# Chunk products of the transformed weight moved behind their low parts, with stores from ScalarE and loads in two transfers

## The chip, the core and the metric

The kernel runs on one core of one Trainium2 chip. Its engines run side by side, each through its own list in order, and meet through semaphores: TensorE (PE in the profile), VectorE (DVE), ScalarE (ACT), GpSimd (POOL) and SyncE (SP), which in this kernel issues every DMA. The metric is the time of one execution on the device in microseconds (us), lower is better.

## The reference

One block with adaptive layer norm: linear attention, then a gated FFN whose hidden vector goes through a Walsh-Hadamard transform (`fwht`). Shapes: batch 4, sequence 512, width 512, hidden 2048, 16 heads of 32; everything in float32.

```python
mod = (silu(c) @ wmod).reshape(4, 6, 1, -1)
sa, ca, ga, sb, cb, gb = (mod[:, i] for i in range(6))   # ga, gb: magnitude at least 0.25
h  = layernorm(x) * (1 + ca) + sa
q, k, v = (heads(h @ w.T + bias) for ...)
qp, kp = elu(q) + 1, elu(k) + 1
attn = (qp @ (kp.T @ v)) / (qp . sum(kp) + EPS)
x  = x + ga * (attn @ o_w.T + o_b)
h  = layernorm(x) * (1 + cb) + sb
hidden = fwht(silu(h @ W1.T) * (h @ W3.T))
x  = x + gb * (hidden @ W2.T)
```

The kernel does not transform `hidden`. The transform is symmetric, so it is applied to `W2` instead, once, ahead of the FFN.

## The kernel before

Precision: every float32 product is made of three matmuls of 128x512, on a high part (`_hi`, type float32r) and a low part (`_lo`, what the high part lacks); `three` (L545) issues them at L547, L548 and L549. So each operand is first split: ScalarE or VectorE writes a value `val`, ScalarE copies it to `_hi` (`to_hi`, L859), GpSimd subtracts to get `_lo` (L1508).

Stages: a prologue; then attention for batches b = 0 to 3 (loop at L734 on TensorE, and a loop of the same steps on each engine), up to about 300 us; then the FFN, up to the end. Within a batch TensorE runs: the normaliser of the batch before (for b >= 1), four k tiles, four v tiles with the attention products of the batch before between them (`attend`, L623), q tiles 0 and 1, the key-value products (`key_values`, L636), q tiles 2 and 3, then four o tiles (output projection of the batch before) with the transposes of the next batch's normalised input between them (two behind o0, two behind o1, L587). In batch 3 the normaliser stands between o0 and o1. A projection tile is 12 matmuls into one of two banks `pj`; the transposes and the chunk products share the two banks `tr`.

The chunks: `W2` is transposed and transformed in eight chunks of 64 of its 512 rows. Chunk n goes through: load into `c_raw` (SyncE, `load_chunk`, L399: four transfers of 32 partitions), transpose into `c_tr` (VectorE, `chunk_transpose`, L1139), high part `c_hi` (ScalarE, L917), low part `c_lo` (VectorE, L1146), product with the Hadamard matrix `had_r` (TensorE, `hadamard`, L660, four matmuls), scaling out of the two `tr` banks back into `c_tr` (ScalarE, `chunk_out`, L921), store to the DRAM scratch `w2t_dram` (SyncE, `store_chunk`, L406). There is one buffer of each kind, so the transpose of chunk n + 1 waits for the store of chunk n. `chunk_at(b, j)` is chunk 3(b-1)+j: batches 1 and 2 take three chunks each, batch 3 two. The products stand behind k0 (j = 0), behind v2 (j = 1) and behind q3 (j = 2).

The order on each engine is written out by hand, with each wait. Of the steps that matter here: on ScalarE `feature_exp` (L873; lin, neg and exp of a k or q tile), `to_hi`, the high part `st_hi` of the key-value state (L1017), and `modulate` (L861), which empties the transposes; on VectorE `feature` (L1163, writes `val`), `st_lo` (L1360), the residual (L1222), the reciprocal (L1179).

Of the kernel before, what the change touches and what calls it, by code (L numbers as in the profile page):

```python
# [26 lines left out]
P = 128  # L27
# [20 lines left out]
def build(nc, x, q_w, q_b, k_w, k_b, v_w, v_b, o_w, o_b, W1, W2, W3, c, wmod, out):  # L48
# [5 lines left out]
    with ctx:  # L54
# [95 lines left out]
        c_lo = put("c_lo", [P, NBLK, DC], F32R, r_c + 3 * CB)  # L150
        ident = new("ident", [P, P])
# [128 lines left out]
        for b in range(NB):  # L280
            for t in range(TT):
                use(pj_at, ("k", b, t))
                use(exp_at, ("k", b, t))
                if t >= 1:
                    use_split(("k", b, t - 1), dve_at)
                if t == 0 and b >= 1:
                    use_chunk(chunk_at(b, 0))
            if b >= 1:
                use_split(("a", b - 1, 0), dve_at)
            use_split(("k", b, TT - 1), dve_at)  # L290
            for t in range(TT):
                use(pj_at, ("v", b, t))
                if t >= 1 and b >= 1:
                    use_split(("a", b - 1, t), dve_at)
                if t == 2 and b >= 1:
                    use_chunk(chunk_at(b, 1))
            for t in range(TT):
                use(pj_at, ("q", b, t))
                use(exp_at, ("q", b, t))
                use_split(("q", b, t), dve_at)  # L300
            if b >= 1:
                use_chunk(chunk_at(b, 2))
# [83 lines left out]
        def _(sp):  # L386
# [89 lines left out]
            for b in range(NB):  # L476
                if b >= 1:
                    store_chunk(chunk_at(b, 0))
# [6 lines left out]
                if b >= 1:  # L485
                    if b < NB - 1:
                        load_chunk(chunk_at(b, 2))
                    store_chunk(chunk_at(b, 1))
# [8 lines left out]
                if 1 <= b < NB - 1:  # L497
                    load_chunk(chunk_at(b + 1, 0))
                    store_chunk(chunk_at(b, 2))
# [4 lines left out]
                if b == 0:  # L504
                    load_chunk(chunk_at(1, 1))
                    sp.wait_ge(wmx_used, 4)
                    sp.wait_ge(col_ps, 1)
                    sp.wait_ge(st_g, 16)
                    load_ga(0)
                    load_ga(1)  # L510
                for t in range(TT):
                    if b >= 1:
                        store_x1(b - 1, t)
                    if t >= 1:
                        load_xt(b, t - 1)
                    if t == 2 and 1 <= b < NB - 1:
                        load_chunk(chunk_at(b + 1, 1))
# [26 lines left out]
        def _(pe):  # L544
# [189 lines left out]
            for b in range(NB):  # L734
                if b >= 1:
                    normaliser(b - 1)
                for t in range(TT):
                    project_tile("k", b, t)
                    if t == 0 and b >= 1:
                        hadamard(chunk_at(b, 0))  # L740
# [13 lines left out]
                for t in range(TT):  # L754
                    project_tile("v", b, t)
                    if t == 2 and b >= 1:
                        hadamard(chunk_at(b, 1))
# [94 lines left out]
        def _(act):  # L852
# [76 lines left out]

# [41 lines left out]
            for b in range(NB):  # L971
                if b >= 1:
                    normaliser_epsilon(b - 1)
                for t in range(TT):
# [10 lines left out]
                    if t == 0 and b >= 1:  # L985
                        chunk_out(chunk_at(b, 0))
                    if t >= 1:
                        to_hi(("k", b, t - 1))
                if b >= 1:
                    inverse_out(b - 1, 0)  # L990
                for t in range(TT):
# [4 lines left out]
                    if t == 1 and b >= 1:  # L996
                        chunk_to_hi(chunk_at(b, 1))
# [9 lines left out]
                    if t == 2 and b >= 1:  # L1007
                        chunk_out(chunk_at(b, 1))
                for t in range(TT):
# [3 lines left out]
                    if t == 2 and b >= 1 and chunk_at(b, 2) is not None:  # L1013
                        chunk_to_hi(chunk_at(b, 2))
# [4 lines left out]
                if b >= 1 and chunk_at(b, 2) is not None:  # L1019
                    chunk_out(chunk_at(b, 2))  # L1020
                if b + 1 < NB:
# [8 lines left out]
                    chunk_to_hi(chunk_at(b + 1, 0))  # L1030
# [52 lines left out]
        def _(dve):  # L1083
# [222 lines left out]
            for b in range(NB):  # L1306
                if b >= 1:
                    inverse(b - 1)
                for t in range(TT):
# [11 lines left out]
                    if b >= 1 and t == 1:  # L1321
                        inverse_lo(b - 1)
                if b == 0:
# [4 lines left out]
                if b >= 1:  # L1328
                    chunk_transpose(chunk_at(b, 1))
                for t in range(TT):  # L1330
# [7 lines left out]
                    if t == 1 and b >= 1:  # L1338
                        chunk_to_lo(chunk_at(b, 1))
# [5 lines left out]
                for t in range(TT):  # L1345
# [4 lines left out]
                    if t == 1:  # L1350
                        mean_variance(n)
                    if t == 2:
                        if b >= 1 and chunk_at(b, 2) is not None:
                            chunk_transpose(chunk_at(b, 2))
# [3 lines left out]
                    if t == 3:  # L1358
                        dve.wait_ge(st_hi_done, b + 1)
                        nc.vector.tensor_tensor(st_lo[:, :], st32[:, :], st_hi[:, :].bitcast(F32), ALU.subtract).then_inc(st_split, 1)  # L1360
                        if b >= 1 and chunk_at(b, 2) is not None:
                            chunk_to_lo(chunk_at(b, 2))
# [3 lines left out]
                for t in range(TT):  # L1366
                    if b == 0:
                        for kt in range(2 * t, min(2 * t + 2, KT)):
                            weight_transpose(OW, kt)
                    if b >= 1:  # L1370
# [11 lines left out]
                    if t == 2:  # L1382
                        if b < NB - 1:
                            chunk_transpose(chunk_at(b + 1, 0))
                        else:
                            attention(b, 0)
                    if t == 3 and b < NB - 1:
                        chunk_to_lo(chunk_at(b + 1, 0))
# [238 lines left out]
```

## Time and profile before

| | us |
|---|---|
| median of 3 runs | 859.9 (859.71 to 860.02) |
| the profiled execution | 859.45 |
| its span in the profile | 857.70 |
| TensorE busy in the span | 810.6 (95%) |
| VectorE, ScalarE, GpSimd busy | 422.5, 282.1, 371.1 |

The profile shows one execution. TensorE's busy time counts matmuls that overlap, so what it loses is read from its idle time, from the distance between starts, and from the granted clock. That clock has two levels, 2.4 GHz (1.00 in the profile) and 1.2 GHz (0.50); a stretch between shows a mixture.

### The profile page before, as it was taken

Reading aid. Unit: us, or ns where it says so; the run is one execution under the profiler, and the core shown is the slowest. Engines: PE = TensorE matmul, PEld = TensorE weight load, DVE = VectorE, ACT = ScalarE, POOL = GpSimd, SP = SyncE. Lnnn points to the kernel's source line nnn. Section 1 sums busy time; section 2 is a strip of 40 time slices with the busy share of each in tenths; the row PEclk is TensorE's granted clock in tenths of the full one; section 3 lists DMA queues with packets and bytes.
Section 4 is the critical chain, followed back from the end, with each engine's and each line's share of the span. In section 5 each row is a group of like instructions: output and inputs, shape, how many; then the busy total and the mean of one; then the engine's idle time right before and its main releaser. Section 6 shows DMA issues by size and latency. Waiting matters only on the chain.

```text
span 857.7 us, 10700 instructions
## 1 busy us (share of the span) xinstructions
PE 810.6 (95%) x3609; PEld 646.1 (75%) x3609; DVE 422.5 (49%) x652; ACT 282.1 (33%) x453; POOL 371.1 (43%) x288
## 2 busy tenths in 40 slices
PE   6896998998999799999999999999999999999997
PEld 3673676776777578778888888888888888888885
DVE  5777455656657747534434434334334434433333
ACT  3646546455456335412212212122112112211111
POOL 4336224634736656654325324423522532442232
PEclk9998998999999999999999999999999999999999
DMA  8855312621454255111101101100200200000112
GB/s 239 182 133 171 100 50 55 197 55 50 147 135 124 99 158 130 24 34 24 26 25 26 24 26 23 27 24 13 36 21 10 42 0 24 0 0 1 49 55 93
DMA packets 134907, 56.86 MB, mean 66 GB/s; under 512 B 113484, under 2 KB 115536, under 8 KB 134872
## 3 DMA queue, kind: packets, MB, share of 16 engines
q1 hardware_dynamic: 134872, 56.42, 25.3%
q8 instruction: 19, 0.31, 0.1%
q14 instruction: 16, 0.13, 0.0%
HBM read 43.79 MB, written 12.60 MB: 66 GB/s over the span
## 4 chain that ended last, share of the span: by engine, by line
PE 80%; DVE 8%; ACT 4%; issue 3%; POOL 2%; DMA 2%; SPq 1%; POOLq 0%; DVEq 0%; ACTq 0%
PE bank L547 25%; PE bank L549 25%; PE bank L548 25%; PE bank L655 1%; DVE c_tr L1143 1%; DMA w_hadamard_scratch<-c_tr 1%; DVE c_lo L1148 1%; DMA gb_bc<-g_scratch 1%; PE bank L668 1%; PE bank L587 1%; POOL h_lo L1508 1%; ACT val L869 1%; DVE val L1194 1%; POOL f_lo L1492 1%; DMA xa<-_attn_hidden_states_dram 1%
## 5 line engine op out<-in xcount | busy, mean ns | idle before, releaser
L380 POOL TENSOR_TENSOR x1res<-x1res,ot 128x512 f32<-128x512 f32 x126 | 163.0, 1294 | 204.5 <-DVE ot L1419 193.9
L547 PE MATMUL bank<-h_hi,f_hi 128*128 128x512 f32 x512 | 201.6, 394 | 2.3 <-POOL h_lo L1508 1.3
L549 PE MATMUL bank<-h_hi,f_lo 128*128 128x512 f32 x512 | 200.9, 392 | 0.0
L548 PE MATMUL bank<-h_lo,f_hi 128*128 128x512 f32 x512 | 200.7, 392 | 0.0
L1419 DVE TENSOR_TENSOR ot<-bank,gb_bc 128x512 f32<-128x512 f32 x128 | 87.9, 691 | 97.2 <-POOL x1res L380 59.8
L1433 DVE TENSOR_TENSOR hid<-bank,gate 128x512 f32<-128x512 f32 x64 | 44.2, 691 | 168.7 <-PE bank L549 162.7
L1054 ACT ACTIVATE gate<-bank 128x512 f32<-128x512 f32 x64 | 38.2, 597 | 237.0 <-PE bank L549 237.0
L547 PEld LDWEIGHTS bank<-h_hi,f_hi 128*128 128x128 f32 x512 | 96.1, 188 | 25.5 <-POOL h_lo L1508 2.5
L549 PEld LDWEIGHTS bank<-h_hi,f_lo 128*128 128x128 f32 x512 | 96.1, 188 | 21.7
L548 PEld LDWEIGHTS bank<-h_lo,f_hi 128*128 128x128 f32 x512 | 96.2, 188 | 21.4
L1059 ACT ACTIVATE hd_hi<-hid 128x512 fp32r<-128x512 f32 x64 | 40.5, 632 | 186.3 <-DVE hid L1433 186.3
L547 PE MATMUL bank<-f_hi,hd_hi 128*128 128x512 f32 x256 | 100.1, 391 | 1.1 <-DVE hd_lo L1435 1.1
L549 PE MATMUL bank<-f_hi,hd_lo 128*128 128x512 f32 x256 | 99.8, 390 | 0.0
L548 PE MATMUL bank<-f_lo,hd_hi 128*128 128x512 f32 x256 | 99.7, 389 | 0.0
L1492 POOL TENSOR_TENSOR f_lo<-ftr,f_hi 128x1024 fp32r<-128x1024 f32 x15 | 36.0, 2400 | 106.7 <-ACT f_hi L936 106.7
L1435 DVE TENSOR_TENSOR hd_lo<-hid,hd_hi 128x512 fp32r<-128x512 f32 x64 | 46.0, 719 | 44.7 <-ACT hd_hi L1059 44.7
L547 PEld LDWEIGHTS bank<-f_hi,hd_hi 128*128 128x128 f32 x256 | 48.1, 188 | 11.6 <-DVE hd_lo L1435 1.6
L548 PEld LDWEIGHTS bank<-f_lo,hd_hi 128*128 128x128 f32 x256 | 48.1, 188 | 10.1
L549 PEld LDWEIGHTS bank<-f_hi,hd_lo 128*128 128x128 f32 x256 | 48.1, 188 | 10.2
L547 PE MATMUL bank<-w_hi,h_hi 128*128 128x512 f32 x128 | 51.8, 404 | 4.0 <-DVE w_lo L1137 2.2
L548 PE MATMUL bank<-w_lo,h_hi 128*128 128x512 f32 x128 | 51.2, 400 | 0.0
L549 PE MATMUL bank<-w_hi,h_lo 128*128 128x512 f32 x128 | 51.2, 400 | 0.0
(175 smaller groups left out, 1176.4 us busy)
## 6 DMA issues: line engine op xcount, KB each, us to landing
fraw<-in_L_ffn_W_dram SPq DMA_DIRECT2D x256, 32.0 KB, 1.9
wmx<-in_L_wmod_dram SPq DMA_DIRECT2D x4, 1024.0 KB, 5.1
c_raw<-in_L_ffn_W_dram SPq DMA_DIRECT2D x32, 128.0 KB, 2.9
xt<-_attn_hidden_states_dram SPq DMA_DIRECT2D x16, 256.0 KB, 3.0
w_hadamard_scratch<-c_tr SPq DMA_DIRECT2D x8, 512.0 KB, 4.1
x_scratch<-xt SPq DMA_DIRECT2D x16, 256.0 KB, 2.4
f2raw<-w_hadamard_scratch SPq DMA_DIRECT2D x8, 512.0 KB, 3.7
x1res<-x_scratch SPq DMA_DIRECT2D x4, 1024.0 KB, 6.8
```

The lines of the kernel that those rows point to most:

```text
L380: eng.tensor_tensor(xr, xr, ot[:, t % 2, :], ALU.add).then_inc(added, 1)
L547: nc.tensor.matmul(o, l_hi, r_hi, start=first, stop=False)
L548: nc.tensor.matmul(o, l_hi, r_lo, start=False, stop=False)
L549: return nc.tensor.matmul(o, l_lo, r_hi, start=False, stop=last)
L587: mm = nc.tensor.transpose(tr[tr_at[key] % 2][:, t * P:(t + 1) * P], src[:, t, kt * P:(kt + 1) * P], ident[:, :])
L655: mm = nc.tensor.matmul(o[:, 0:VG], kp_hi[:, t, ds_], v[:, t, g, :], start=first, stop=last)
L1054: nc.scalar.activation(gate32[:, :], gate_ps[:, :], ACT.Silu).then_inc(gate_used, 1)
L1059: nc.scalar.activation(hd_hi[:, i, :], hid32[:, :], ACT.Copy).then_inc(hid_hi, 1)
L1419: nc.vector.tensor_tensor(ot[:, t % 2, :], out_ps[t][:, :], gb_bc[:, b, :], ALU.mult).then_inc(contrib, 1)
L1433: nc.vector.tensor_tensor(hid32[:, :], up_ps[:, :], gate32[:, :], ALU.mult).then_inc(up_used, 1)
L1435: nc.vector.tensor_tensor(hd_lo[:, i, :], hid32[:, :], hd_hi[:, i, :].bitcast(F32), ALU.subtract).then_inc(hid_lo, 1)
L1492: nc.gpsimd.tensor_tensor((f1_lo, f3_lo)[which][par][:, :, :], ftr[:, :, :], (f1_hi, f3_hi)[which][par][:, :, :].bitcast(F32), ALU.subtrac ...
```

## The change

1. The steps of a chunk are spread out. The product of j = 0 now stands behind v1, that of j = 1 behind the key-value products, that of j = 2 behind k0 of the next batch; the other engines' steps on the chunk move with it, each into a place one or more tiles ahead of the product.
2. `chunk_out` writes to a new name, `c_out`, on the bytes of `c_hi`, and ScalarE itself issues the store. So the next chunk's transpose no longer waits for the store, but the next `c_hi` does (`st_chunk`).
3. A chunk is loaded by two transfers over 128 partitions in place of four over 32.

```diff
+        c_out = put("c_out", [P, NBLK, DC], F32, r_c + 2 * CB)
...
             def load_chunk(n):
                 if n >= 1:
                     sp.wait_ge(chunk_tr, n)
-                for q in range(NQ):
-                    src = W2[n * DC:(n + 1) * DC, q * D:(q + 1) * D].rearrange("(v j) i -> j v i", j=Q32)
-                    sp.dma_start(c_raw[Q32 * q:Q32 * q + Q32, :, :], src).then_inc(ld_chunk, 16)
-
-            def store_chunk(n):
-                sp.wait_ge(chunk_evac, 2 * (n + 1))
-                sp.dma_start(w2t_dram[:, :, n * DC:(n + 1) * DC], c_tr[:, :, :]).then_inc(st_chunk, 16)
+                for v in range(DC // Q32):
+                    r0 = n * DC + v * Q32
+                    src = W2[r0:r0 + Q32, :].rearrange("j (q i) -> q j i", i=D)
+                    sp.dma_start(c_raw[:, v, :], src).then_inc(ld_chunk, 16)
...
                     project_tile("k", b, t)
-                    if t == 0 and b >= 1:
-                        hadamard(chunk_at(b, 0))
+                    if t == 0 and b >= 2:
+                        hadamard(chunk_at(b - 1, 2))
...
                     project_tile("v", b, t)
-                    if t == 2 and b >= 1:
-                        hadamard(chunk_at(b, 1))
+                    if t == 1 and b >= 1:
+                        hadamard(chunk_at(b, 0))
...
                 key_values(b)
+                if b >= 1:
+                    hadamard(chunk_at(b, 1))
                 for t in range(2, TT):
                     project_tile("q", b, t)
-                if b >= 1 and chunk_at(b, 2) is not None:
-                    hadamard(chunk_at(b, 2))
...
             def chunk_to_hi(n):
                 act.wait_ge(chunk_tr, n + 1)
+                if n >= 1:
+                    act.wait_ge(st_chunk, 16 * n)
                 nc.scalar.activation(c_hi[:, :, :], c_tr[:, :, :], ACT.Copy).then_inc(chunk_hi, 1)
...
-                    nc.scalar.activation(c_tr[:, i * NBLK // 2:(i + 1) * NBLK // 2, :],
+                    nc.scalar.activation(c_out[:, i * NBLK // 2:(i + 1) * NBLK // 2, :],
                                          tr[tr_at[key] % 2][:, :].rearrange("p (b d) -> p b d", d=DC),
                                          ACT.Copy, scale=float(HID) ** -0.5).then_inc(chunk_evac, 1)
+                act.wait_ge(chunk_evac, 2 * n + 2)
+                nc.scalar.dma_start(w2t_dram[:, :, n * DC:(n + 1) * DC], c_out[:, :, :]).then_inc(st_chunk, 16)
...
             def chunk_transpose(n):
-                dve.wait_ge(ld_chunk, 16 * NQ * (n + 1))
-                if n >= 1:
-                    dve.wait_ge(st_chunk, 16 * n)
+                dve.wait_ge(ld_chunk, 16 * (DC // Q32) * (n + 1))
```

Where the moved steps stand now. VectorE: transpose of j = 0 behind `inverse_lo` in the k tiles, its low part behind the last k feature; transpose of j = 1 in v tile 2, its low part in q tile 1; transpose of j = 2 behind `st_lo` in q tile 3, its low part ahead of the last residual. ScalarE: `c_hi` of j = 0 at the end of k tile 3, of j = 1 in q tile 0, of j = 2 behind `modulate`; `chunk_out` with its store in v tile 2 (j = 0), in q tile 2 ahead of `st_hi` (j = 1), in k tile 1 of the next batch (j = 2). SyncE loads chunk j = 0 behind the first `store_x1` of the o tiles, j = 1 at the head of a batch, j = 2 next; in batch 3 it waits for the last store ahead of `load_f2(0)`, as before.

ScalarE in the last q tiles of batch 2, before (`qp_hi` is the high part of a q tile, lin, neg, neg the three steps of `feature_exp`, `val` with `modc` the first step of `modulate`):

```order
L859 ACTIVATE qp_hi<-val 128x512 [waits val_dve]
L919 ACTIVATE c_hi<-c_tr 128x1024 [waits chunk_tr]
L1017 ACTIVATE st_hi<-st_89 128x576 [waits st_ready]
L885 ACTIVATE lin<-bank,qb_col 128x512 [waits pj_full,val_dve]
L886 ACTIVATE neg<-bank,qb_neg 128x512
L888 ACTIVATE neg<-neg 128x512 [waits relu_ready]
L859 ACTIVATE qp_hi<-val 128x512 [waits val_dve] x2
L926 ACTIVATE c_tr<-bank 128x512 [waits tr_full] x2
L869 ACTIVATE val<-bank,modc 128x512 [waits split_lo,tr_full]
```

The same place on ScalarE now:

```order
L852 ACTIVATE qp_hi<-val 128x512 [waits val_dve]
L921 ACTIVATE c_out<-bank 128x512 [waits tr_full] x2
L925 DMA w_hadamard_scratch<-c_out 2048x1x64 [waits chunk_evac]
L1016 ACTIVATE st_hi<-st_89 128x576 [waits st_ready]
L878 ACTIVATE lin<-bank,qb_col 128x512 [waits pj_full,val_dve]
L879 ACTIVATE neg<-bank,qb_neg 128x512
L881 ACTIVATE neg<-neg 128x512 [waits relu_ready]
L852 ACTIVATE qp_hi<-val 128x512 [waits val_dve] x2
L862 ACTIVATE val<-bank,modc 128x512 [waits split_lo,tr_full]
```

One `c_hi` ahead of `st_hi` has become two `c_out` and a store; the two copies out of the banks that stood ahead of `modulate` are gone from there.

VectorE at the same place of batch 2, before:

```order
L1170 SCALAR_TENSOR_TENSOR val<-lin,neg 128x512 [waits split_lo,q_lin,exp_ready]
L1360 TENSOR_TENSOR st_lo<-st_89,st_hi 128x576 [waits st_hi_done]
L1148 TENSOR_TENSOR c_lo<-c_tr,c_hi 128x1024 [waits chunk_hi]
L1170 SCALAR_TENSOR_TENSOR val<-lin,neg 128x512 [waits split_lo,q_lin,exp_ready]
L1231 TENSOR_TENSOR ot<-bank,ga_bc 128x512 [waits x1_ready,pj_full,ld_ga1]
```

And now:

```order
L1166 SCALAR_TENSOR_TENSOR val<-lin,neg 128x512 [waits split_lo,q_lin,exp_ready]
L1357 TENSOR_TENSOR st_lo<-st_89,st_hi 128x576 [waits st_hi_done]
L1139 STREAM_TRANSPOSE c_tr<-c_raw 128x1024 [waits ld_chunk]
L1166 SCALAR_TENSOR_TENSOR val<-lin,neg 128x512 [waits split_lo,q_lin,exp_ready]
L1227 TENSOR_TENSOR ot<-bank,ga_bc 128x512 [waits x1_ready,pj_full,ld_ga1]
```

Between `st_lo` and the value of the last q tile there stands a transpose in place of a low part, and the transpose no longer waits for a store.

## Rows read from the trace of the kernel before

**Rows 1.** Waits by engine, longest in total: us, times, longest us.

```profile
PE bank L668 <- DVE c_lo L1148: 16.7, 6, 4.0
```

**Rows 2.** Timeline of TensorE: start, us, engine, line, operation; in brackets the idle before it.

```profile
83.63 0.50 PE L668 MATMUL bank<-c_hi,had_r 128*128 128x512 f32 x1 [3.99 <-DVE c_lo L1148]
113.46 0.50 PE L668 MATMUL bank<-c_hi,had_r 128*128 128x512 f32 x1 [2.03 <-DVE c_lo L1148]
180.51 0.50 PE L668 MATMUL bank<-c_hi,had_r 128*128 128x512 f32 x1 [1.34 <-DVE c_lo L1148]
```

**Rows 3.** Stretches: length, busy PE, PEld, DVE, ACT, POOL (instructions), clock, DMA share, GB/s.

```profile
83.60:88.10 4.50, 4.47 (x13) 3.52 (x14) 3.78 (x2) 0.66 (x2) 0.00 (x0) 0.62 0.56 156
113.40:118.00 4.60, 4.54 (x20) 3.77 (x21) 1.39 (x3) 2.12 (x5) 1.38 (x2) 1.00 0.00 0
136.90:142.50 5.60, 5.58 (x13) 4.41 (x14) 1.65 (x1) 1.60 (x3) 3.62 (x3) 0.50 0.18 42
204.00:207.50 3.50, 3.46 (x8) 2.79 (x9) 1.66 (x1) 1.60 (x3) 2.21 (x2) 0.51 0.00 0
71.00:75.00 4.00, 3.68 (x10) 0.68 (x9) 1.34 (x3) 3.94 (x8) 3.56 (x4) 0.58 0.86 288
```

**Rows 4.** The chunk buffer's instructions: duration ns min/median/max, first and last start; then landing.

```profile
L926 ACT ACTIVATE c_tr<-bank x16: 577/588/608, 88.6 to 249.7; 128x512 f32<-128x512 f32 x16
L1143 DVE STREAM_TRANSPOSE c_tr<-c_raw x8: 1889/1974/2015, 79.3 to 238.8; 128x1024 f32<-128x1024 f32 x8
L919 ACT ACTIVATE c_hi<-c_tr x8: 1040/1046/1063, 81.3 to 242.6; 128x1024 fp32r<-128x1024 f32 x8
L1148 DVE TENSOR_TENSOR c_lo<-c_tr,c_hi x8: 1209/1216/1627, 82.4 to 245.3; 128x1024 fp32r<-128x1024 f32 x8
L408 SPq DMA_DIRECT2D w_hadamard_scratch<-c_tr x8: 539/546/645, 98.5 to 250.4; - x8
...
DMA to landing us min/median/max: 4.0/4.1/7.1
```

**Rows 5.** Timeline of ScalarE, q and o tiles of batch 2.

```profile
197.42 0.69 ACT L885 ACTIVATE lin<-bank,qb_col 128x512 f32<-128x512 f32 x1 [4.02 <-PE bank L549]
...
199.78 1.04 ACT L919 ACTIVATE c_hi<-c_tr 128x1024 fp32r<-128x1024 f32 x1
200.72 0.67 ACT L1017 ACTIVATE st_hi<-st 128x576 fp32r<-128x576 f32 x1
...
203.11 0.61 ACT L859 ACTIVATE qp_hi<-val 128x512 fp32r<-128x512 f32 x1
...
210.05 0.78 ACT L869 ACTIVATE val<-bank,modc 128x512 f32<-128x512 f32 x1 [2.76 <-PE bank L587]
210.86 0.63 ACT L859 ACTIVATE h_hi<-val 128x512 fp32r<-128x512 f32 x1
```

**Rows 6.** Timeline of VectorE: end of batch 0, start of batch 1, q tile 3 of batch 2.

```profile
77.74 1.67 DVE L1244 SCALAR_TENSOR_TENSOR gr<-gr,gs 4x512 f32<-4x512 f32 x1
...
83.50 3.34 DVE L1184 RECIPROCAL inv<-bank 16x512 f32<-16x512 f32 x1
...
201.42 1.43 DVE L1360 TENSOR_TENSOR st_lo<-st,st_hi 128x576 fp32r<-128x576 f32 x1 [0.32 <-ACT st_hi L1017]
```

**Rows 7.** Timeline of TensorE: transposes in batch 0, then in batch 2 with the next matmul.

```profile
69.37 0.63 PE L587 MATMUL bank<-ident,xa 128*128 128x128 f32 x4 [2.54 <-ACT val L869]
...
209.42 1.04 PE L587 MATMUL bank<-ident,xa 128*128 128x128 f32 x8
210.21 0.48 PE L547 MATMUL bank<-w_hi,at_hi 128*128 128x512 f32 x1
```

**Rows 8.** Timeline of GpSimd, the last two q tiles of batch 3.

```profile
268.95 2.54 POOL L1508 TENSOR_TENSOR qp_lo<-val,qp_hi 128x512 fp32r<-128x512 f32 x2 [1.61 <-ACT qp_hi L859]
```

**Rows 9.** Timeline of SyncE's issues: a chunk store and the issue behind it.

```profile
166.33 0.55 SPq L408 DMA_DIRECT2D w_hadamard_scratch<-c_tr  x1
166.92 2.34 SPq L426 DMA_DIRECT2D ga_bc<-g_scratch  x1
```

More of the change, by code:

```diff
@@ L301, in build @@
             if b >= 1:
-                use_chunk(chunk_at(b, 2))
+                use_chunk(chunk_at(b, 1))
             for t in range(TT):
@@ L477, in _ @@
                 if b >= 1:
-                    store_chunk(chunk_at(b, 0))
+                    load_chunk(chunk_at(b, 1))
                 if b >= 2:
@@ L515, in _ @@
                         load_xt(b, t - 1)
-                    if t == 2 and 1 <= b < NB - 1:
-                        load_chunk(chunk_at(b + 1, 1))
+                    if t == 0 and 1 <= b < NB - 1:
+                        load_chunk(chunk_at(b + 1, 0))
                 load_xt(b, TT - 1)
@@ L738, in _ @@
                     project_tile("k", b, t)
-                    if t == 0 and b >= 1:
-                        hadamard(chunk_at(b, 0))
+                    if t == 0 and b >= 2:
+                        hadamard(chunk_at(b - 1, 2))
                     if t == 1 and b == 1:
@@ L755, in _ @@
                     project_tile("v", b, t)
-                    if t == 2 and b >= 1:
-                        hadamard(chunk_at(b, 1))
+                    if t == 1 and b >= 1:
+                        hadamard(chunk_at(b, 0))
                     if t < TT - 1 and b >= 1:
@@ L984, in _ @@
                         weight_to_hi(VW, t)
-                    if t == 0 and b >= 1:
-                        chunk_out(chunk_at(b, 0))
+                    if t == 1 and b >= 2:
+                        chunk_out(chunk_at(b - 1, 2))
                     if t >= 1:
                         to_hi(("k", b, t - 1))
+                    if t == 3 and b >= 1:
+                        chunk_to_hi(chunk_at(b, 0))
                 if b >= 1:
@@ L995, in _ @@
                         to_hi(("k", b, TT - 1))
-                    if t == 1 and b >= 1:
-                        chunk_to_hi(chunk_at(b, 1))
                     if b == 0 and t == 2:
@@ L1007, in _ @@
                     if t == 2 and b >= 1:
-                        chunk_out(chunk_at(b, 1))
+                        chunk_out(chunk_at(b, 0))
                 for t in range(TT):
@@ L1012, in _ @@
                         to_hi(("q", b, t - 1))
-                    if t == 2 and b >= 1 and chunk_at(b, 2) is not None:
-                        chunk_to_hi(chunk_at(b, 2))
+                    if t == 0 and b >= 1:
+                        chunk_to_hi(chunk_at(b, 1))
+                    if t == 2 and b >= 1:
+                        chunk_out(chunk_at(b, 1))
                     if t == 2:
@@ L1018, in _ @@
                 to_hi(("q", b, TT - 1))
-                if b >= 1 and chunk_at(b, 2) is not None:
-                    chunk_out(chunk_at(b, 2))
                 if b + 1 < NB:
@@ L1029, in _ @@
                             weight_to_hi(OW, kt)
-                    chunk_to_hi(chunk_at(b + 1, 0))
+                    if b >= 1:
+                        chunk_to_hi(chunk_at(b, 2))
             act.wait_ge(mod_ready, 4)
@@ L1322, in _ @@
                         inverse_lo(b - 1)
+                        chunk_transpose(chunk_at(b, 0))
                 if b == 0:
@@ L1328, in _ @@
                 if b >= 1:
-                    chunk_transpose(chunk_at(b, 1))
+                    chunk_to_lo(chunk_at(b, 0))
                 for t in range(TT):
@@ L1337, in _ @@
                             attention(b - 1, t + 1)
-                    if t == 1 and b >= 1:
-                        chunk_to_lo(chunk_at(b, 1))
+                    if t == 2 and b >= 1:
+                        chunk_transpose(chunk_at(b, 1))
                     if t == 3 and b == 0:
@@ L1350, in _ @@
                     if t == 1:
+                        if b >= 1:
+                            chunk_to_lo(chunk_at(b, 1))
                         mean_variance(n)
                     if t == 2:
-                        if b >= 1 and chunk_at(b, 2) is not None:
-                            chunk_transpose(chunk_at(b, 2))
                         key_value_state(b)
@@ L1369, in _ @@
                             weight_transpose(OW, kt)
+                    if t == 3 and 1 <= b < NB - 1:
+                        chunk_to_lo(chunk_at(b, 2))
                     if b >= 1:
@@ L1381, in _ @@
                         gate(1, kv_bank[0][0:NB, :], 5)
[L1382 to L1388, printed above, removed]
+                    if t == 2 and b == NB - 1:
+                        attention(b, 0)
             for g in range(1, KT):
```

11 lines of the change are left out of this document (3 added, 8 removed).

## The prediction, made before the changed kernel had run

> **What bounds the kernel now.** I read the page first: TensorE is busy 95% of the span and most of the chain that ended last, so a change helps only where TensorE stands still or runs slowly. Then the waits by engine: in the attention stages one wait outweighs all others, the chunk product's first matmul for the low part `c_lo`, 16.7 us in six waits [rows 1]. Then TensorE's timeline at that line: the six are three of about 4.0 us (in batch 1 behind k0 and behind q3, in batch 2 behind q3), one of 2.0 and two of 1.34 behind v2 [rows 2]. The cause is the row of steps transpose, `c_hi`, `c_lo`, of 2.0, 1.0 and 1.2 us, which ends just where the product stands [rows 4]. Last the stretches behind the waits: behind each wait of 4 us the granted clock is 0.50 to 0.62, and matmuls start about 0.43 us apart; behind the wait of 2.0 us it is 1.00, with 20 starts in 4.6 us, 0.23 each [rows 3].
>
> **What the change takes away.** The waits, 16.7 us. The slow stretches: 13 starts in 4.5 us, 13 in 5.6 and 8 in 3.5 [rows 3], against 0.23 each, so 1.5 + 2.6 + 1.7 = 5.8 us. Together **22.5 us**. All of it is on the path, as nothing else ran on TensorE then. The product's four matmuls are only moved. The two loads in place of four save SyncE issues, and loads of chunks hold nobody up (no row of the waits names them), so they count as nothing; the cover is several tiles between a chunk's load and its transpose. Each place where a new step of the chunk lands has to be gone through, since TensorE now comes earlier to everything behind it.
>
> **Batches 1 and 2, transposes behind o1.** This is the largest cost. Let Q be the end of q2 on TensorE; the first ScalarE step on it starts at Q + 0.3 (197.42, so Q = 197.12) [rows 5]. Before, `c_hi` came at Q + 2.66 and `st_hi` at Q + 3.60. Now two `c_out` (0.59 each, about 0.95 as a pair), the wait for their own end (0.15) and the store's issue stand ahead of `st_hi`. No row has an issue on ScalarE; SyncE's rows for this very transfer are 0.54 to 0.65 [rows 4]; the same list has an issue of 2.34 right behind a store [rows 9]. I take 0.55, the row of the same transfer, and keep 0 and 2.34 as ends. Together 1.7, so `st_hi` starts at Q + 4.35. `st_lo` starts 0.7 behind it and takes 1.4 [rows 5, 6]: Q + 6.4. Then the transpose, 2.0 [rows 4]: Q + 8.4, the value of q3 0.7: Q + 9.1, its high part 0.55: Q + 9.65, the first `modulate` 0.8 [rows 5]: Q + 10.45. TensorE meanwhile: q3, o0, o1 of 12 matmuls at 0.23 (2.77 each) and eight transposes (0.8) [rows 7]: Q + 9.1. The transposes behind o1 need the two `tr` banks that `modulate` empties. The first waits 1.35; the second value comes 0.54 + 0.78 later [rows 5], at Q + 11.8, and waits another 1. Together **2.4 us in each of two batches, 4.8**. Before, `modulate` waited 2.76 us for TensorE there [rows 5], since TensorE had waited 4 at the product: the wait changes sides, in part.
>
> **The clock behind these waits.** The same pattern stands in batch 0: a wait of 2.54 us between transposes [rows 7], and 0.58 of the clock in the stretch behind [rows 3]. The wait of 2.03 between full tiles left it at 1.00. Mine are 2.4 us in two pieces around transposes, nearer to the first. I count one slow stretch of 1.7 us (the shortest of those above) in each batch: **3.4**, with ends 0 and 5.2.
>
> **Batch 3, normaliser.** It stands behind o0, and needs the low parts of q2 and q3. Before, GpSimd made them at 268.95 to 271.5 [rows 8], just in time. In batch 3 the two `c_out` and the store are wholly new ahead of `st_hi`, 1.7 us; the product has moved behind the key-value products, so TensorE too comes 0.9 later than if it had not. Low part of q2: Q + 7.35 + 1.27, of q3: 1.27 more, Q + 9.9. TensorE is at the third group at Q + 2.77 + 2.77 + 0.8 + 1.4 = Q + 7.75 and waits 0.9, at the fourth another 0.6. **1.5 us**.
>
> **Batch 1, k tiles.** VectorE's gate steps end at 79.4, and the reciprocal of 3.34 us [rows 6] now follows at once; before, TensorE stood at the product then. Its key bias, ScalarE's steps on k0 and k1 and the two copies `mrx` (0.55 to 1.2 each) end at about 87.9; TensorE, without the 4 us wait and the product, comes to their columns at 86.8 and waits for the first only: **0.6**.
>
> **k and v tiles of batches 2 and 3.** GpSimd's ten steps of 1.27 [rows 8] from the low part of q3 on hold the last residual, then come the reciprocal and the bias of k0, at about Q + 27.0; TensorE starts k2 there at Q + 27.0, or 1.7 later with the slow clock. The low part of j = 0 is ready about when v1 ends, since ScalarE has `c_out`, a store and `c_hi` more in these tiles. That `c_hi` waits for the store of the chunk before, issued some 4.5 us ahead, with a landing of 4.0 to 7.1 [rows 4]. I take 0.3 in each: **0.6**; 0 and 2.5 each are the ends.
>
> What is queued behind the stores: on ScalarE `to_hi` of an attention tile and a value copy (v tile 2), `st_hi` (above), `to_hi` of k0 (k tile 1). Waiting for `st_chunk` in q tile 0 costs nothing: the store was issued two tiles earlier. In batch 3 SyncE waits for the last store some 17 us later than before, and loads of the FFN follow; the f2raw they bring is needed by ScalarE about 4 us after it can land, the others 5 us or more after: nothing, or up to 2 if these margins are wrong. Past 300 us nothing is touched.
>
> **Sum.** 22.5 - 4.8 - 3.4 - 1.5 - 0.6 - 0.6 = 11.6. From the profiled execution's 859.45 that is 847.85; it lies 0.45 below the median of the runs, so from 859.9: **848.3 us**.
>
> **Two rules beside it.** A chunk store with other transfers in flight landed in 7.1 us, alone in 4.0 [rows 4]. The Trainium skill, DMA: Bandwidth & Descriptors, section Issuing engines are not separate DMA queues, says why a second issuer doesn't help there: transfers started by any engine run on the same 16 engines and interleave, and only the sequencer's issue time is saved. By it the late landings stay, which is the third rival below. And SyncE took 2.34 us to issue right behind a store [rows 9]. Perfetto Trace Analysis in the Trainium skill, section DMA Instruction — HWDGE, says that an issuing engine waits for a lock on the descriptor generator, which two engines share, and holds until its descriptors are made; by that, ScalarE's issue could be long wherever SyncE issues too, which is the fourth and fifth rival.
>
> **Rivals.**
> 1. Forecast: waits go, smaller ones come behind o1 and in batch 3. 848.3, within about 844 to 852. 0.63.
> 2. The new waits stay short, the clock stays full (ScalarE's issue costs nearly nothing, so 0.55 less at each, and less still where VectorE's transpose is early): 22.5 less some 4, 841. For it: the busy share of ScalarE is only 33%. Against it: the sum of steps behind q2 leaves no room. 0.10.
> 3. The product still waits, in part: a store with loads beside it lands in 7.1 us, `c_hi` and `c_lo` in the k tiles of batches 2 and 3 come 2.5 late each, 853.3. So would a change that doesn't do what it says. 0.13.
> 4. Each issue on ScalarE holds it 2.34 us, 1.8 more than I take: three times in q tile 2, twice in k tile 1, three times in v tile 2 (there 1.25 of it is covered): 9.0 + 1.7, about 859. No change. 0.06.
> 5. **Slower:** the issue holds ScalarE as long as the transfer runs, 4.1 us: 3.55 more, 5 x 3.55 + 3 x 2.3 = 24.7, so 873. It decides from an issue of about 2.5 us on: 5 x 1.95 + 3 x 0.7 = 11.9, all that was gained. Against it: SyncE's rows for the same transfer. 0.08.
>
> **Range and chances.** Out of the range may stay the fifth and part of the second: 841 to 857. Faster by over 0.2% (1.7 us, about what a measurement of this kernel tells from no change): 0.63 + 0.10 + 0.13 = 0.86; within it 0.06; slower 0.08.
>
> **What would show it.** Right: TensorE's waits for `c_lo` sum to under 2 us; a wait of transposes (L587's line) for `modulate` of 2 to 3 us in batches 1 and 2, a clock near 0.5 for 3 to 4 us behind it; a wait for low parts of q in the normaliser of batch 3; stores on ScalarE's list of about 0.5 us. Wrong: the `c_lo` waits are still there (third rival), a store on ScalarE over 1 us (fourth, fifth), or a transposes' wait under 1 us with the clock at 1.00 (second). A new wait past 283 us, where the last batch's tail and the FFN's first loads stand, would be one that I have at nothing.

## The result, and the profile after

| | us, median | range | ratio to before |
|---|---|---|---|
| before | 859.84 | 859.71 to 860.02 | |
| after | 845.52 | 843.93 to 846.28 | 0.9831 (0.9814 to 0.9848) |

The change takes 14.3 us away, where 11.6 were forecast. The profiled execution of after took 846.28, with a span of 844.6; its span is 13.1 shorter than before's 857.7. It was the slowest of the four executions, so what is read from it below adds up to 13.1 and not to 14.3.

The waits of TensorE in the first 330 us of after (us in total, times, longest us):

```profile
PE bank L580 <- ACT val L862: 6.6, 6, 2.5
...
PE bank L540 <- DVE ot L1227: 2.1, 1, 2.1
PE bank L580 <- DVE xh L1108: 2.1, 1, 2.1
...
PE bank L540 <- DVE lin L1152: 1.6, 2, 0.8
PE bank L540 <- POOL qp_lo L1502: 1.2, 2, 0.8
```

The line of [rows 1] has no successor: the chunk product, now L661, waits for nothing. What is new is small and spread out. All six waits of the first line are for `modulate`: two of batch 0, which before had too, and four behind o1, which are new. TensorE's timeline of after shows the new ones where they stand:

```profile
134.00 0.63 PE L580 MATMUL bank<-ident,xa 128*128 128x128 f32 x4 [1.36 <-ACT val L862]
135.24 0.66 PE L580 MATMUL bank<-ident,xa 128*128 128x128 f32 x4 [0.61 <-ACT val L862]
...
151.77 0.50 PE L540 MATMUL bank<-w_hi,h_hi 128*128 128x512 f32 x1 [0.79 <-DVE lin L1152]
...
256.89 0.40 PE L540 MATMUL bank<-qp_hi,st_hi 128*16 128x512 f32 x1 [0.81 <-POOL qp_lo L1502]
258.14 0.40 PE L540 MATMUL bank<-qp_hi,st_hi 128*16 128x512 f32 x1 [0.38 <-POOL qp_lo L1502]
...
285.34 0.50 PE L540 MATMUL bank<-w_hi,atz_hi 128*128 128x512 f32 x1 [2.12 <-DVE ot L1227]
...
298.59 1.09 PE L580 MATMUL bank<-ident,xh 128*128 128x128 f32 x8 [2.07 <-DVE xh L1108]
```

These are the transposes behind o1 of batch 1 (in batch 2 the pair stands at 196.44 and 197.68, with the same two waits), k2 of batch 2 (in batch 3 at 214.21), two groups of the normaliser of batch 3, and two places in the tail of the attention, of which more below.

The stretches behind o1, and behind the wait of 2.54 us in batch 0 (columns as in [rows 3]):

```profile
134.00:138.00 4.00, 3.39 (x18) 2.76 (x19) 0.00 (x0) 3.88 (x6) 3.92 (x4) 1.00 0.10 37
196.40:200.40 4.00, 3.35 (x18) 2.75 (x19) 0.00 (x0) 3.88 (x6) 3.92 (x4) 1.00 0.01 4
71.00:77.00 6.00, 5.81 (x16) 1.74 (x15) 2.63 (x5) 5.90 (x11) 5.56 (x6) 0.55 0.74 253
```

Behind o1 the clock is full in both batches, against the forecast. In batch 0 it is near half, as in [rows 3], and here for longer.

ScalarE's timeline, q tile 2 of batch 1 (ACTq is its issue of a transfer), and then the rows of `c_out` with the landing:

```profile
123.54 0.69 ACT L878 ACTIVATE lin<-bank,qb_col 128x512 f32<-128x512 f32 x1 [4.89 <-PE bank L542]
...
125.90 1.07 ACT L921 ACTIVATE c_out<-bank 128x512 f32<-128x512 f32 x2
127.00 0.54 ACTq L925 DMA_DIRECT2D w_hadamard_scratch<-c_out  x1
127.58 0.69 ACT L1016 ACTIVATE st_hi<-st 128x576 fp32r<-128x576 f32 x1 [0.62 <-ACT c_out L921]
```

```profile
L925 ACTq DMA_DIRECT2D w_hadamard_scratch<-c_out x8: 542/542/668, 109.5 to 251.9; - x8
...
DMA to landing us min/median/max: 4.1/4.4/4.9
```

`st_hi` starts 4.04 us behind the first step on q2; the forecast's places, Q + 0.3 and Q + 4.35, are 4.05 apart. Ahead of these steps ScalarE stood idle for 4.89 us.

### The profile page after: what moved, and what is told of

Read it like the earlier page. It is cut to its first block, busy times and chain, and to the rows that moved or that the text cites. A ratio compares the mean times of both kernels' runs of the same rounds, so it can differ in the third digit from the quotient of the medians.

```text
span 844.6 us, 10684 instructions
## 1 busy us (share of the span) xinstructions
PE 805.6 (95%) x3609; PEld 641.3 (76%) x3609; DVE 421.4 (50%) x652; ACT 282.4 (33%) x453; POOL 372.2 (44%) x288
## 4 chain that ended last, share of the span: by engine, by line
PE 80%; DVE 5%; POOL 4%; ACT 4%; issue 3%; DMA 2%; SPq 0%; ACTq 0%; POOLq 0%; DVEq 0%
PE bank L540 25%; PE bank L542 25%; PE bank L541 25%; POOL h_lo L1502 2%; PE bank L648 1%; ACT val L862 1%; POOL xt L1519 1%; DMA gb_bc<-g_scratch 1%; PE bank L676 1%; DVE val L1166 1%; DVE inv L1180 1%; DMA wm<-in_L_wmod_dram 1%; POOL f_lo L1486 1%; POOL xt L374 1%; ACT lin L878 0%
## 5 line engine op out<-in xcount | busy, mean ns | idle before, releaser
L540 PEld LDWEIGHTS bank<-f_hi,hd_hi 128*128 128x128 f32 x256 | 48.1, 188 | 11.6 <-DVE hd_lo L1429 1.6
```

The costliest lines, as they stand in the source:

```text
L540: nc.tensor.matmul(o, l_hi, r_hi, start=first, stop=False)
```

## The experiments

Ratios stand to runs of before on the same chip, with their 95% interval.

**The parts of the change apart: the buffer and its transfers, without the order.** Two kernels keep before's order. `cout_alone` writes the results to `c_out`, that is on the bytes of `c_hi` and no longer into `c_tr`, and nothing else; `parts_2_3` adds the stores by ScalarE and the loads in two transfers. The lines that `cout_alone` changes, without the declaration and the store's new source:

```diff
 def chunk_transpose(n):
-    if n >= 1:
-        dve.wait_ge(st_chunk, 16 * n)
 def chunk_to_hi(n):
+    if n >= 1:
+        act.wait_ge(st_chunk, 16 * n)
 def chunk_out(n):
-        nc.scalar.activation(c_tr[...
+        nc.scalar.activation(c_out[...
```

> The order of before, with the two other parts of the change: c_out, stores issued by ScalarE, loads in two transfers. Theory: the gain comes from the order alone. The six waits for c_lo stay at 15 to 18 us, the half clock behind three of them too, and the time is 858 to 862, ratio to before 0.998 to 1.002. Rival: part of the gain comes from the transposes no longer waiting for a store, and from SyncE's freed queue; then the c_lo waits shrink by several us and the time is at most 854.

> The order of before, stores by SyncE, loads in four transfers: only the results go to c_out, and the wait for a store moves from the transpose on VectorE to c_hi on ScalarE. Theory: the 2.5 us that the two parts without the order gained are this alone: in batch 1 the transpose of the second chunk stood 2.38 us for the store of the first, which landed in 7.1 us, and the product behind v2 waited 2.03 for it. That wait goes, the other five stay at 14 to 16 us, and the time is 856.5 to 858. Rival: it needed ScalarE as issuer or the two-transfer loads (a store from SyncE lands late and holds c_hi as it held the transpose); then the wait behind v2 stays above 1 and the time is 859 or more.

`parts_2_3` took 857.32 us, 0.9973 (0.9963 to 0.9983); `cout_alone` 856.23, 0.9953 (0.9940 to 0.9967). My theory had `parts_2_3` at no change, and was wrong on that: it lay 2.7 us below its before. The wait for the store went in `cout_alone` as I then said, and its time came 0.3 us below the range. VectorE in before, where the second chunk of batch 1 is transposed, and TensorE's waits in `cout_alone`:

```profile
105.75 1.95 DVE L1143 STREAM_TRANSPOSE c_tr<-c_raw 128x1024 f32<-128x1024 f32 x1 [2.38 <-DMA w_hadamard_scratch<-c_tr]
```

```profile
PE bank L669 <- DVE c_lo L1149: 14.9, 5, 4.3
```

One of the six waits, that of 2.03 us [rows 2], did not come from the length of the chunk's steps. The transpose stood 2.38 us for a store that landed late, since result and next transpose shared a buffer. In `cout_alone` the slowest store still takes 7.0 us to land, from SyncE and with loads in four transfers; nobody waits for it, and five waits are left. So the other place for the results is the part of this that gains. I did not list it among the parts with a price. The wait is about half of the 4.1 us that `cout_alone` lies below its before. In its profile the half clock behind q3 of batch 1 also lasts shorter, which is worth 1.0 us, and the transposes that wait in batch 0, ahead of all chunk products, come 0.75 us earlier; that these two come from the change is not shown.

**The parts apart: the order, with stores and loads as they were.** `order_alone` is after with stores by SyncE and loads in four transfers. `sync_stores` undoes only the stores, `four_loads` only the loads; `after_again` is after itself, on the same chip as these two. `c_out` stays in all of them, so what the order would gain with the results in `c_tr` was not run. The edit of the stores, without the places in SyncE's list where `store_chunk` is called:

```diff
-                act.wait_ge(chunk_evac, 2 * n + 2)
-                nc.scalar.dma_start(w2t_dram[...], c_out[:, :, :]).then_inc(st_chunk, 16)
+            def store_chunk(n):
+                sp.wait_ge(chunk_evac, 2 * (n + 1))
+                sp.dma_start(w2t_dram[...], c_out[:, :, :]).then_inc(st_chunk, 16)
```

> The order of after, but stores issued by SyncE (each behind its own wait) and chunk loads in four transfers; c_out stays, since a store from c_tr would hold the next transpose. Theory: the order gives the whole gain, and ScalarE saves 0.6 us ahead of st_hi in batches 1 to 3, so that the waits behind o1 are some 0.6 shorter: 843 to 846. Rival: SyncE, which now stands at a store until ScalarE has written c_out, issues chunk loads and later transfers too late, a product or the FFN's first loads wait, and the time is 848 or more.

> The changed kernel once more, beside the three that follow. Theory: the granted clock behind a wait of about 2 us is not settled (in after the 1.36 and 0.61 behind o1 left it at 1.00, in stall_o1 1.45 and 0.61 halved it), so this execution may show a half clock behind o1 in either batch, for 1.7 us lost each; all waits are as in after within 0.1 us, and the time is 844 to 847. Rival: the two waits are just short of what halves the clock, and both batches show 1.00 again.

> After, with the stores issued by SyncE, loads in two transfers as in after. Theory: ScalarE's issue, with the wait for its own copies 0.73 us from c_out to st_hi, is paid behind o1 in batches 1 and 2 and in the normaliser of batch 3, so the first wait behind o1 is 0.63 in place of 1.36, the normaliser's pair 0.4 in place of 1.19, and the time 1.3 to 2.3 us below after_again. Rival: SyncE's queue is late by the wait for the store, chunk loads and the FFN's first loads move, and the time is that of after_again within 0.5 us.

> After, with the chunk loads in four transfers as before. Theory: chunk loads lie far ahead of the transposes that need them, so nothing on TensorE moves and the time is that of after_again within 0.8 us. Rival: four transfers of 32 partitions hold SyncE or the transfers longer, a transpose waits for its load, and the time is over 1 us longer.

| kernel | us, median | ratio |
|---|---|---|
| order_alone | 844.03 | 0.9818 (0.9803 to 0.9834) |
| sync_stores | 843.52 | 0.9810 (0.9792 to 0.9828) |
| after_again | 845.28 | 0.9826 (0.9808 to 0.9845) |
| four_loads | 845.69 | 0.9829 (0.9811 to 0.9847) |

Order and `c_out` together give the whole gain, and a little more than the whole. The loads move nothing: 845.69 against 845.28, with ranges that overlap. The stores by ScalarE cost 1.8 us: `sync_stores` lay at 843.13 to 844.11 and `after_again` at 844.40 to 846.07. The timeline of TensorE in `sync_stores` shows where:

```profile
131.54 0.63 PE L588 MATMUL bank<-ident,xa 128*128 128x128 f32 x4 [0.63 <-ACT val L870]
132.78 0.66 PE L588 MATMUL bank<-ident,xa 128*128 128x128 f32 x4 [0.61 <-ACT val L870]
...
254.48 0.40 PE L548 MATMUL bank<-qp_hi,st_hi 128*16 128x512 f32 x1 [0.37 <-POOL qp_lo L1508]
```

The first wait behind o1 falls from 1.36 to 0.63, that is by 0.73 in each of two batches, and of the normaliser's 0.81 and 0.38 one is left: 1.46 + 0.82 = 2.3 of waits, of which 1.8 reached the end. The 0.73 is an issue of 0.54 and the wait of ScalarE for its own copies: from the start of `c_out` to that of `st_hi` it is 1.68 us in after and 0.95 in `sync_stores`.

**The cause of the new waits.** If copies, store and transpose delay `modulate`, they can be put where ScalarE and VectorE stand idle. `evac_early` moves the first two into ScalarE's 4.89 us ahead of q2; `evac_early_tr_late` also moves the transpose behind the second residual; `three_moves` takes on k2's wait as well; `two_moves_sync` is the second of these with stores by SyncE. The added lines, without those that they replace:

```diff
                 for t in range(TT):
+                    if t == 2 and b >= 1:
+                        chunk_out(chunk_at(b, 1))          # evac_early
                     feature_exp(("q", b, t))
...
                         residual(b - 1, t)
+                    if t == 1 and 1 <= b < NB - 1:
+                        chunk_transpose(chunk_at(b, 2))    # evac_early_tr_late
...
+                    if t == 3 and 1 <= b < NB - 1:
+                        inverse(b)                         # three_moves
                     if b >= 1:
                         residual(b - 1, t)
```

> After, with the two c_out copies and the store of the second chunk moved ahead of q tile 2 on ScalarE, where it stands idle for 4.9 us. Theory: they are what delays st_hi, and through st_lo, the transpose and q3's value the transposes behind o1 (waits of 1.36 and 0.61) and the normaliser of batch 3 (0.81 and 0.38). st_hi starts 1.6 us earlier, the waits behind o1 fall from 1.97 to at most 0.7 in both batches, the normaliser waits less than 0.4; part of it is lost again at k2 (0.79 now), whose key bias hangs on GpSimd's chain, so 841.5 to 844. Rival: TensorE's end of q3 or the transpose on VectorE sets the time of modulate, the waits stay above 1.5 and the time is within 0.1% of after.

> As evac_early, and the transpose of the third chunk moved on VectorE from behind st_lo to behind the second residual, where VectorE stands idle for 7 us. Theory: nothing is left ahead of q3's value, the transposes behind o1 do not wait at all, and what is left is k2's wait for VectorE, up to 2 us, since GpSimd's residuals do not come as much earlier: 840.5 to 843. Rival: the waits go, but all of it is lost again at k2, and the time equals that of evac_early within 0.05%.

> As evac_early_tr_late, and the reciprocal of the normaliser in batches 2 and 3 moved on VectorE ahead of the last residual. Theory: k2 waits (0.52 and 0.49 there) only because the last residual waits for GpSimd's sums (3.9 us of idle time) with reciprocal and key biases queued behind it; with the reciprocal ahead, the bias of k0 comes some 0.7 to 3 us earlier, k2 waits for nothing, and the time is 1.0 below, some 837.1. Rival: k2's bank itself hangs on the last residual or on GpSimd, the wait stays or moves to the next k tile, and the time stays within 0.3 us of evac_early_tr_late's 838.1.

> evac_early_tr_late (copies and store ahead of q tile 2, transpose behind the second residual) with the stores issued by SyncE. Theory: there ScalarE issues the store of the second chunk in 4.9 us of idle time, and those of the others ahead of high parts that are not late, so nothing is left to gain: the time is that of evac_early_tr_late, 838.1, within 0.8 us. Rival: the issue costs 0.7 us wherever it stands, and the time is 1.5 us lower.

| kernel | us, median | ratio |
|---|---|---|
| evac_early | 841.00 | 0.9785 (0.9769 to 0.9801) |
| evac_early_tr_late | 838.14 | 0.9750 (0.9734 to 0.9765) |
| three_moves | 839.37 | 0.9752 (0.9739 to 0.9765) |
| two_moves_sync | 837.57 | 0.9737 (0.9719 to 0.9755) |

All that TensorE still waits for between 120 and 260 us, in `evac_early`, then in `evac_early_tr_late`, then in `three_moves`:

```profile
131.77 0.66 PE L580 MATMUL bank<-ident,xa 128*128 128x128 f32 x4 [0.47 <-ACT val L862]
148.33 0.50 PE L540 MATMUL bank<-w_hi,h_hi 128*128 128x512 f32 x1 [0.77 <-DVE lin L1152]
192.63 0.66 PE L580 MATMUL bank<-ident,xa 128*128 128x128 f32 x4 [0.45 <-ACT val L862]
209.17 0.50 PE L540 MATMUL bank<-w_hi,h_hi 128*128 128x512 f32 x1 [0.78 <-DVE lin L1152]
```

```profile
147.11 0.50 PE L540 MATMUL bank<-w_hi,h_hi 128*128 128x512 f32 x1 [0.52 <-DVE lin L1152]
206.52 0.50 PE L540 MATMUL bank<-w_hi,h_hi 128*128 128x512 f32 x1 [0.49 <-DVE lin L1152]
```

```profile
145.95 0.50 PE L540 MATMUL bank<-w_hi,h_hi 128*128 128x512 f32 x1 [0.88 <-DVE ot L1227]
206.06 0.50 PE L540 MATMUL bank<-w_hi,h_hi 128*128 128x512 f32 x1 [0.88 <-DVE ot L1227]
```

The pair behind o1 falls from 1.97 to 0.47 and then to nothing, and the normaliser's wait is gone already in the first. Both gained somewhat more than I had put down. `three_moves` gained nothing, and its rival was right: with the reciprocal ahead, k2's wait for the key bias goes, but the last residual now stands behind the reciprocal, and k1, the tile ahead of k2, waits 0.88 for its bank. In `evac_early_tr_late` the last residual waits 3.87 us for GpSimd's sums; in `three_moves` it waits for the reciprocal's 3.35 us in place of them. Where ScalarE issues in idle time the issue costs nothing that shows: `two_moves_sync` and `evac_early_tr_late` have overlapping ratios. All four beat before and after; the last three take about 2.5% off before.

**The clock behind a wait.** Two kernels on the base of `evac_early_tr_late`, whose TensorE does not stand still there, put waits of several lengths behind o1 (extra transposes on VectorE) and ahead of a product (extra subtractions). Each ran once, for its profile (845.78 and 851.50 us). The extra lines, without the waits between them:

```diff
+                if 1 <= b < NB - 1:                        # stall_o1
+                    for _ in range(1 + b):
+                        nc.vector.transpose(c_tr[...], c_raw[...])
                 feature(("q", b, TT - 1))
...
+                            for _ in range(b + 2):         # stall_product
+                                nc.vector.tensor_tensor(c_lo[...], c_tr[...], c_tr[...], ALU.subtract)
                             chunk_to_lo(chunk_at(b, 1))
```

> evac_early_tr_late with extra transposes of 2 us on VectorE ahead of q3's value, two in batch 1 and three in batch 2, so that TensorE stands behind o1 for longer than after's 1.36 and 0.61. Waits there of some 2.5 us in batch 1 and 4.5 in batch 2, first and second together. Theory: the length of the standstill decides; behind 2.5 the granted clock stays at 1.00, as behind after's 2.0, and behind 4.5 it is 0.5 to 0.6 for about 3.5 us, as behind the products' waits of 4. Rival (the prediction's step): with transposes around it a wait of 2 to 3 us is enough for the half clock, so it falls in both batches. Second rival: it falls in neither.

> evac_early_tr_late with extra subtractions of 1.2 us on VectorE ahead of the low part of the second chunk, three in batch 1, four in batch 2, five in batch 3 (they leave the results as they are), so that the product behind the key-value products waits some 1.8, 3.0 and 4.2 us. Theory: the granted clock behind it stays at 1.00 behind 1.8, and falls to 0.5 to 0.6 behind 4.2; behind 3.0 either is possible. Rival: it does not fall behind any, since the half clock of before came from something else than the standstill, such as the batch in which it stood.

In `stall_product` the product waited 1.66, 2.92 and 4.17 us. The 4 us behind each wait:

```profile
119.90:123.90 4.00, 4.00 (x18) 3.28 (x19) 3.97 (x17) 1.09 (x2) 2.67 (x2) 1.00 0.23 53
182.90:186.90 4.00, 4.00 (x11) 3.19 (x12) 3.97 (x17) 1.19 (x2) 2.68 (x2) 0.59 0.01 2
248.30:252.30 4.00, 3.95 (x9) 3.15 (x10) 3.97 (x17) 1.19 (x2) 2.68 (x2) 0.50 0.00 0
```

Behind 1.66 the clock stays full; behind 2.92 and 4.17 it falls to the lower of its two levels (0.50 is 1.2 of 2.4 GHz), with 9 to 11 matmuls where 18 had stood, as my theory had it. In `stall_o1` the waits were 1.45 and 0.61 in batch 1, 3.41 and 0.15 in batch 2:

```profile
132.20:136.20 4.00, 3.38 (x15) 2.64 (x16) 1.60 (x1) 3.87 (x6) 3.92 (x4) 0.77 0.19 26
196.80:200.80 4.00, 3.85 (x13) 3.06 (x14) 1.60 (x1) 3.87 (x6) 3.92 (x4) 0.50 0.01 4
```

The waits came out shorter than I had meant. Here the clock fell in both, also behind 1.45 and 0.61, where after's 1.36 and 0.61 had left it full; my theory, that length decides and that up to 2.5 us leave it full, failed. And `four_loads`, with after's waits behind o1 to the hundredth, has the clock at 1.00 in batch 1 and falling in batch 2:

```profile
133.90:137.90 4.00, 3.39 (x18) 2.73 (x19) 0.00 (x0) 3.86 (x6) 3.92 (x4) 1.00 0.22 34
196.40:200.40 4.00, 3.39 (x14) 2.69 (x15) 0.00 (x0) 3.87 (x7) 3.92 (x4) 0.71 0.02 4
```

The tail of the attention, whose steps on TensorE no kernel changes, shows such a case too. There an o tile waits 1.65 to 1.69 us for `atz_lo` in all fourteen profiles, a few us behind waits of 0.5 and 0.9, and the clock over the 4 us behind it was 1.00 in nine of them and 0.63 to 0.74 in five. After, then `order_alone`:

```profile
277.17:281.17 4.00, 3.69 (x18) 2.63 (x19) 3.19 (x6) 0.78 (x2) 3.92 (x4) 1.00 0.80 269
274.45:278.45 4.00, 3.74 (x13) 2.85 (x14) 3.20 (x6) 0.77 (x2) 3.92 (x4) 0.63 0.86 303
```

So length decides only at the upper end: between 60 and 325 us the clock fell behind every wait of 2.5 us or more, in every profile, and behind waits of 1.66 to 2.14 us it fell in some and not in others. A wait of about 2 us around transposes left the clock full in five of the six places that after, `after_again` and `four_loads` show, and not in the sixth. In `after_again` it was 1.00 in both batches, as its rival had it, and only the kernel beside it told the two theories apart. What decides in a given place stays open.

## Why the prediction was right, and where it was wrong

**The waits (16.7 us): right in size, in part wrong in cause.** All six are gone. The prediction put all of them down to the row of steps of the chunk; `cout_alone` shows that the one of 2.03 hung on a late store, and that `c_out` alone takes it away. The order takes the other five.

**The slow stretches (5.8 us): the mechanism held, the size was not measured by itself.** They stood behind three of these waits, and no product waits now. `stall_product` brings a wait of 4.17 us back, and the half clock comes with it.

**Transposes behind o1 (4.8 us): the mechanism held, the size was 3.9.** The chain copies, store, `st_hi`, `st_lo`, transpose, q3's value, `modulate` is shown by taking links out: without the store the first wait is 0.73 shorter, without copies and store ahead of it the pair is 1.5 shorter, without the transpose too nothing is left. The first of the two waits was 1.36, where the prediction had 1.35; the second, given as another 1 us, was 0.61, since the first four transposes ran in the meantime.

**The clock behind these waits (3.4 us): the largest miss.** The step was "one slow stretch of 1.7 us in each batch", taken from the nearer of two rows. In the profiled execution it was 0 in both batches, the lower end that the prediction had named. The runs show that neither row was the right one alone: it comes or stays away behind the same wait, and it stayed away in five of six places. That it stayed away twice in this execution is luck in part. Nor is such a stretch lost in full where it comes. In `four_loads` it made TensorE 1.57 us later from the pair behind o1 of batch 2 to k0, but only 0.29 to k2, which then no longer waited its 0.79 for VectorE (214.41 there, 214.21 in after, 0.09 apart ahead of it). So the step was wrong on the chance and on the price. The second rival had the clock right and the waits wrong.

**Normaliser of batch 3 (1.5 us): held**, with 1.19 by the two rows.

**k tiles: both small terms wrong.** "Comes to their columns at 86.8 and waits for the first only: 0.6" did not happen in the profiled execution of after, whose waits have no such line; in seven of the other ten profiles with the new order TensorE waits 0.16 to 0.40 there. "I take 0.3 in each" for batches 2 and 3 was 0.79 in each, 1.6 in all, for the reason given: GpSimd's sums hold the last residual, and reciprocal and key bias are queued behind it. The early TensorE met a chain that had not moved as far.

**ScalarE's issue: right.** 0.54 to 0.67 for eight stores, where 0.55 was taken; rivals four and five, with 2.34 and 4.1, are out. Only one of the eight, at 234.41, fell among issues of SyncE (six loads in 3.79 us from 232.90 on), and it took 0.57. Perfetto Trace Analysis in the Trainium skill, section DMA Instruction — HWDGE, says that an issuing engine can wait for a lock on the descriptor generator. None of the eight rows shows such a wait, but with one meeting they hardly put the rule to the test. `sync_stores` is 1.8 us faster: what SyncE saved was worth nothing, and what ScalarE paid stood on the path.

**The third rival (late landings) fell.** Stores land in 4.1 to 4.9 us now, and no product waits. The late landing went with the order and not with the issuer: with before's order the slowest store took 7.0 us from SyncE (`cout_alone`) and 7.7 from ScalarE (`parts_2_3`), with the new order 4.8 from SyncE (`sync_stores`) and 4.9 from ScalarE. DMA: Bandwidth & Descriptors in the Trainium skill, section Issuing engines are not separate DMA queues, says that transfers run on the same DMA engines whoever starts them, and that a second issuer saves only the sequencer's time. These landings agree. "What the change adds in loads: nothing" held, by `four_loads`.

**"Past 300 us nothing is touched": held at the end, not in between.** In before the wait of 2.12 us at the last batch's o tiles stood at 298.90 and the next transposes, for `xh`, at 312.14; in after they stand at 285.34 and 298.59. From the one to the other it is 13.24 us in before and 13.25 in after, and 13.23 to 13.26 in all fourteen profiles. Yet before the second wait was 0.46 and now it is 2.07. The first stretches of TensorE's timeline behind the o tile's wait in before, and the same wait in `four_loads` with the next one:

```profile
299.77 0.63 PE L547 MATMUL bank<-w_hi,atz_hi 128*128 128x512 f32 x1
...
303.36 0.39 PE L547 MATMUL bank<-w_hi,atz_hi 128*128 128x512 f32 x1
...
312.14 1.09 PE L587 MATMUL bank<-ident,xh 128*128 128x128 f32 x8 [0.46 <-DVE xh L1110]
```

```profile
285.38 0.50 PE L539 MATMUL bank<-w_hi,atz_hi 128*128 128x512 f32 x1 [2.12 <-DVE ot L1226]
...
298.61 0.66 PE L579 MATMUL bank<-ident,xh 128*128 128x128 f32 x4 [0.42 <-DVE xh L1107]
```

In before and in `four_loads` the matmuls ran at the half clock behind the o tile's wait (0.63 us each in before, until 303; 0.68 of the clock in the 4 us from 285.4 in `four_loads`), and the wait for `xh` was short; in after the clock stayed full, and TensorE waited that much longer. The row of residuals, statistics and `xh` on VectorE and GpSimd sets this stretch, and a slow clock under it is free.

**The sum.** Between the end of the normaliser in batch 0 and the o tile's wait after 283 us, the profiled execution gained 15.0: its first landmark stood 1.41 later than before (76.47 and 77.88, the last of the normaliser's matmuls) and the second 13.56 earlier. With the forecast's 22.5 and the waits measured it should be 22.5 - 3.9 - 1.2 - 1.6 = 15.8; 0.8 I could not place. The 1.41 was lost in batch 0, ahead of all moved steps: 0.86 up to the transposes there (69.37 before, 70.23 after), the rest in the slow stretch behind them. Over all fourteen profiles, these transposes stand at 68.5 to 70.2, so the 0.86 is no more than profiles differ by there. Another 0.5 was lost behind 285 us, which leaves the 13.1 of the span. So the forecast's 11.6 came out closer than its terms: they were 4.2 too low, mostly for the clock, and 2.7 went elsewhere.

## What to carry to other kernels

A wait that a reordering takes away should be followed to the next engine that is late, and that one's row read for idle time: the 4.9 us in which ScalarE stood idle just ahead of q2 were in the trace, and putting the copies and the store there, and the transpose behind the second residual, gained another 7 us (838.14 against after's 845.28 and 845.52). Where a transpose waits for a store to land, another place for the result is worth a run of its own: it took a wait of 2.03 us away with no change of order. A term for the half clock behind a wait of about 2 us is a chance, not a cost, and costs little or nothing where the next wait is set by another engine (0.29 of 1.57 us in `four_loads`).

## What the runs showed that was not expected

- The granted clock behind the same pair of waits, 1.36 and 0.61 us, was 1.00 over 4 us in one batch and 0.71 in the next, within one execution of `four_loads`.
- A slow stretch of TensorE of some 1.7 us in the tail of the attention cost nothing: the wait for `xh` behind it shrank from 2.07 to 0.42 us.
- An issue of 0.54 us on ScalarE cost 0.73 of the path, as the engine first waits for its own copies.
